# A third expert's fold is moved from the token stage to the start of the attention stage

## What was changed

`LATE` becomes (4, 5, 6). In step NG + 1 of the first stage's transfer queue, after the last group's patches are split and its `u` transposed, the two matrices of expert 4 (1 MB each) are loaded into `late_raw`, the memory of `xf` and `u`, which is now kept to the end of the kernel. `seam_fold` multiplies them into `b_z` as the first work of TensorE in the second block, and ScalarE copies the product to `w12`; the first projection waits for the copy. The gate weights' scratch moves from `xf` to the memory of `h` and `hb`, and half of `w1x`, `w2x` and all of `res` are placed in `late_raw`.

```diff
-LATE = (5, 6)
+LATE = (4, 5, 6)
...
-        patches = ExitStack()
-        xf = sb("xf", [P, 2, KT * G], F32, patches)
+        late_raw = sb("xf_u", [P, 2 * FK * D])
+        xf = late_raw[:, 0:2 * KT * G].rearrange("p (s c) -> p s c", s=2)
+        seam_loaded = sem("seam_loaded")
...
-            h = sb("h", [P, 2, 2, D], F32, pa)
-            hb = sb("hb", [P, 3, 2, D], F32, pa)
-            u = sb("u", [P, 2, 2, D], F32, pa)
+            h_hb = sb("h_hb", [P, 5 * 2 * D], F32, pa)
+            h = h_hb[:, 0:4 * D].rearrange("p (b s d) -> p b s d", b=2, s=2)
+            hb = h_hb[:, 4 * D:10 * D].rearrange("p (b s d) -> p b s d", b=3, s=2)
+            u = late_raw[:, 2 * KT * G:2 * KT * G + 4 * D].rearrange("p (b s d) -> p b s d", b=2, s=2)
...
-                flat = xf[:].rearrange("p s c -> p (s c)")[:, free[0] - size:free[0]]
+                flat = h_hb[:, free[0] - size:free[0]]
...
+                    if isinstance(k.t, int) and k.c == NG + 1:
+                        sp.wait_ge(x_lo, NG)
+                        sp.wait_ge(ut_done, NG)
+                        sp.dma_start(late_raw[:, 0:FK * D], w1t[LATE[0]]).then_inc(seam_loaded, 16)
+                        sp.dma_start(late_raw[:, FK * D:], w2[LATE[0], :, 0:FK * D]).then_inc(seam_loaded, 16)
...
-                    dve.wait_ge(x_hi, NG)
-                    dve.wait_ge(x_lo, NG)
+                    dve.wait_ge(u_done, 2 * NG)
+                    dve.wait_ge(hb_done, NG)
...
-        patches.close()
...
-            w1x, w2x = sb("w1x", [P, 2, FK * D], F32, pb_), sb("w2x", [P, 2, FK * D], F32, pb_)
+            w12x = sb("w12x", [P, 2 * FK * D], F32, pb_)
+            w1x, w2x = ([a[:, i * FK * D:(i + 1) * FK * D] for a in (late_raw, w12x)] for i in range(2))
...
+                        sp.wait_ge(late_ps, 1)
                         for i in range(2):
                             if k.c == 3:
-                                sp.dma_start(w1x[:, i, :], w1t[LATE[i]]).then_inc(wx_loaded, 16)
+                                sp.dma_start(w1x[i], w1t[LATE[1 + i]]).then_inc(wx_loaded, 16)
                             else:
-                                sp.dma_start(w2x[:, i, :], w2[LATE[i], :, 0:FK * D]).then_inc(wx_loaded, 16)
+                                sp.dma_start(w2x[i], w2[LATE[1 + i], :, 0:FK * D]).then_inc(wx_loaded, 16)
...
-                    act.wait_ge(late_ps, i + 1)
-                    A(w12[:, LATE[i], :], b_4[:], ACT.Copy).then_inc(late_out, 1)
+                    act.wait_ge(late_ps, i + 2)
+                    A(w12[:, LATE[1 + i], :], b_4[:], ACT.Copy).then_inc(late_out, 1)
+
+                act.wait_ge(late_ps, 1)
+                A(w12[:, LATE[0], :].rearrange("p (t d) -> p t d", t=FT), b_z[:, :, 0:D], ACT.Copy).then_inc(late_out, 1)
...
+                def seam_fold():
+                    pe.wait_ge(seam_loaded, 2 * 16)
+                    for part in range(FT):
+                        for f in range(FK):
+                            last = mm(b_z[:, part, 0:D], w1x[0][:, f * D + part * P:f * D + (part + 1) * P],
+                                      w2x[0][:, f * D:(f + 1) * D], start=(f == 0), stop=(f == FK - 1))
+                    last.then_inc(late_ps, 1)
+
                 def project(m):
+                    if isinstance(m.t, int) and m.c == 0:
+                        pe.wait_ge(late_out, 1)
...
-                        pe.wait_ge(late_out, 1)
+                        pe.wait_ge(late_out, 2)
                     for f in range(again * FK // 2, (again + 1) * FK // 2):
-                        last = mm(b_4[:, part * D:(part + 1) * D], w1x[:, i, f * D + part * P:f * D + (part + 1) * P],
-                                  w2x[:, i, f * D:(f + 1) * D], start=(f == 0), stop=(f == FK - 1))
+                        last = mm(b_4[:, part * D:(part + 1) * D], w1x[i][:, f * D + part * P:f * D + (part + 1) * P],
+                                  w2x[i][:, f * D:(f + 1) * D], start=(f == 0), stop=(f == FK - 1))
...
+                seam_fold()
                 run(pe, step, 0, NG + 1, 6, 48, FOLD)
...
-            res = sb("res", [P, DEPTH, 2, D], F32, pc)
+            res = late_raw.rearrange("p (b i d) -> p b i d", b=DEPTH, i=2)
```

## What the kernel has to compute

```python
def reference(x, ...):
    h = tok(x)                                  # patches @ W.T + b
    h = h + ssm(layernorm(h))                   # scan over 196 tokens
    h = h + ffn(layernorm(h))
    return h

def ffn(x):
    y1 = ln(x + mha(x))
    return ln(y1 + moe(y1))

def moe(x):                                     # E = 8, FF = 1024, D = 256
    idx = argmax(softmax(x @ wg))               # one expert for each token, with a capacity
    h = einsum('ecd,edf->ecf', disp, w1) + b1
    y = einsum('ecf,efd->ecd', h, w2) + b2
    return where(keep, gate * y[slot], 0.0)
```

## The kernel as it stood

| what | value |
|---|---|
| median of three runs | 1154.2 us |
| the profiled execution's own time | 1154.85 us |
| its span in the trace | 1153.0 us |
| granted TensorE clock, mean | 0.98 |
| TensorE products busy | 1075.9 us (93%) |
| VectorE busy | 966.9 us (84%) |
| ScalarE busy | 737.1 us (64%) |
| GpSimd busy | 753.5 us (65%) |

### Its profile

One profiled execution on the slowest core, in us unless ns is written; L12 is line 12 of the kernel. 1 busy time (PEld: TensorE's weight loads), 2 busy tenths in 40 slices (PEclk: granted clock), 3 DMA queues, 4 the chain that ended last, 5 costly groups with the idle time before them and its releaser, 6 DMA issues.

```text
span 1153.0 us, 35910 instructions
## 1 busy us (share of the span) xinstructions
PE 1075.9 (93%) x11008; PEld 1023.1 (89%) x11009; DVE 966.9 (84%) x2829; ACT 737.1 (64%) x1722; POOL 753.5 (65%) x1054
## 2 busy tenths in 40 slices
PE   3999999999999999987999999999999996799995
PEld 2999999999999999976999999999999995677774
DVE  4888888888789898973688888888888896799997
ACT  3456565656566666652777888787888872466664
POOL 3556776667767777730267677677776776278887
PEclk9999999999999999997999999999999999899998
DMA  8435555546454557324063433333333334788883
GB/s 258 172 124 157 152 167 160 173 139 199 115 163 136 178 148 234 114 86 165 12 203 122 132 123 128 122 126 126 127 128 128 128 102 169 210 280 278 276 273 109
DMA packets 97745, 182.81 MB, mean 159 GB/s; under 512 B 12352, under 2 KB 62914, under 8 KB 96355
## 3 DMA queue, kind: packets, MB, share of 16 engines
q1 hardware_dynamic: 82820, 141.02, 40.1%
q0 software_dynamic: 13264, 39.62, 9.2%
q10 hardware_dynamic: 1584, 1.20, 0.4%
HBM read 115.04 MB, written 67.80 MB: 159 GB/s over the span
## 4 chain that ended last, share of the span: by engine, by line
PE 34%; DVE 11%; issue 4%; DMA 2%; POOL 1%; SPq 1%; DVEq 1%; ACT 0%; POOLq 0%
PE b L171 12%; PE ps_v L171 6%; PE ps_z L171 6%; DVE c_z L1612 4%; DVE res L1638 4%; PE ps_v L1384 3%; PE ps_o L1312 2%; PE ps_o L1412 2%; PE b L1362 2%; DVE c_zg L1629 1%; DMA x<-x_dram 1%; PE ps_z L1351 1%; DVE c_nm L1618 1%; DVEq L88 1%; PE c_ps_y L1681 0%
## 5 line engine op out<-in xcount | busy, mean ns | idle before, releaser
L483 POOL TENSOR_TENSOR xl<-xf,xh 128x512 fp32r<-128x512 f32 x141 | 188.6, 1364 | 135.3 <-ACT xh L364 135.3
L171 PE MATMUL ps_h<-wh,xh 128*128 128x256 f32 x588 | 171.5, 292 | 21.6 <-DVE xl L646 12.7
L171 PE MATMUL ps_h<-wl,xh 128*128 128x256 f32 x588 | 167.2, 284 | 0.0
L171 PE MATMUL ps_h<-wh,xl 128*128 128x256 f32 x588 | 166.3, 283 | 0.0
L1144 POOL DMA_INDIRECT bins<-rows,slot_i x98 | 110.5, 1127 | 59.4 <-POOL slot_i L1138 40.2
L1551 POOL DMA_INDIRECT out<-res,c_idx x106 | 113.4, 1070 | 38.0 <-issue 24.8
L171 PEld LDWEIGHTS ps_h<-wh,xh 128*128 128x128 f32 x588 | 112.5, 191 | 24.8 <-DVE xl L646 12.4
L171 PE MATMUL b<-x2h,wh 128*128 128x256 f32 x392 | 119.4, 305 | 3.6 <-DVE x2l L1172 3.6
L1681 PE MATMUL c_ps_y<-w,yt 128*128 x424 | 112.9, 395 | 9.4 <-DVE c_z L1612 4.4
L171 PEld LDWEIGHTS ps_h<-wh,xl 128*128 128x128 f32 x588 | 112.7, 192 | 0.0
L171 PEld LDWEIGHTS ps_h<-wl,xh 128*128 128x128 f32 x588 | 112.1, 191 | 0.0
(11 more groups left out here) (288 smaller groups left out, 4030.4 us busy)
## 6 DMA issues: line engine op xcount, KB each, us to landing
xf<-xt SPq DMA_DIRECT2D x49, 768.0 KB, 5.2
row<-bins SPq DMA_DIRECT2D x106, 257.5 KB
h_dram<-h1b SPq DMA_DIRECT2D x49, 256.0 KB, 5.5
x_dram<-h1x SPq DMA_DIRECT2D x49, 256.0 KB, 5.5
x<-x_dram SPq DMA_DIRECT2D x98, 128.0 KB, 2.8
rows<-h_dram SPq DMA_DIRECT2D x98, 128.0 KB
w12s<-w1t SPq DMA_DIRECT2D x6, 1024.0 KB, 5.2
w12s<-w SPq DMA_DIRECT2D x8, 516.0 KB, 6.4
```

The lines of the kernel that those rows point to most:

```text
L171: last = nc.tensor.matmul(out_ps, a, b, start=(first and i == 0), stop=(i == len(terms) - 1))
L483: last = nc.gpsimd.tensor_tensor(xl[:, p, part], xf[:, p, part], xh[:, p, part].bitcast(F32), ALU.subtract)
```

## Expected

The prediction took TensorE to bound the token stage and summed -6.3 (token stage), +0.4 (tail) and +2.8 (next stage) to -3.1 us, so 1151.1 us, between 1147.8 and 1154.0.

## On the chip

New time over old: 0.9972, so close to no change.

The changed kernel takes 1151.97 us (median of 13 runs, 1150.24 to 1153.22), against 1155.33 us for the kernel before in the same comparison. The ratio is 0.9972 with a 95% interval of 0.9965 to 0.9979: 3.2 us less. The profiled execution took 1151.94 us, its span is 1150.1 us (1153.0 us before), the mean granted clock 0.986.

A forecast was written before the change was run, and what follows sets the result against it.

The forecast's parts named there:

- -6.3 in the token stage: Token stage: taking expert 4's fold out shortens it by nearly the fold's 6.8 us, forecast 6.3 us less.
- +0.4 in its tail: Token stage's tail: 2 MB of loads ahead of the last five pairs of stores, delay mostly hidden, 0.4 us allowed.
- +2.8 at the seam: Start of the next block: transposes 5.7 us late, 2.9 us returned by a warmer clock; next stage loses 2.8 us.
- took 0.5 us off for that: Token stage: the small idle share of steps without folds takes back a little, from 6.8 us to 6.3 us.
- The fold was to last 9.3 us: Seam: about 5 us of the fold at half clock, so it lasts about 9.3 us and ends near 538.6.
- 2.9 us given back: After the seam's fold: it warms the clock, so first products, transposes included, take some 2.9 us less.
- The rival that the fold would run at the half clock to its end: Seam: whole fold at half clock, 13.6 us, warms nothing; +4.1 us, 1158.3 us; chance of a slower kernel 0.09.

## Afterwards

### Why the prediction was right in sum and not in each of its steps

The prediction was 1151.1 us, 3.1 us less, as -6.3 in the token stage, +0.4 in its tail and +2.8 at the seam. Measured were 3.2 us less (ratio 0.9972, interval 0.9965 to 0.9979). The main cause is as it said: TensorE bounds the first stage (busy for all of a stretch of 60 us with folds), so taking a fold out of it shortens the stage, and the fold costs less at the seam because TensorE idles there for rows of x and because its work raises the clock for what follows. By the traces the first stage ends 6.5 us earlier and 3.6 us are paid afterwards. With the fold put back into the first stage, and everything at the seam left as it is, the kernel took 8.2 us more than the changed one by the ratios.

**The token stage, -6.3 forecast, -5.6 measured.** The fold's 32 instructions take 6.8 us at their pace, but the last transposes of `u` come 5.6 us earlier (498.27 against 503.89). In a stretch of 60 us that held folds TensorE was busy for 60.00 us and is now for 59.05: steps without a fold have waits of their own. The prediction took 0.5 us off for that; in this pair of traces it was 1.2 us, of which the windows show 0.95. The miss of 0.7 is not clear of the spread: these transposes came between 497.86 and 499.14 us in the five kernels without the fold there, and between 502.74 and 505.88 in the three with it.

**The tail, +0.4 forecast, -0.9 measured: the wrong sign.** The prediction said that 2 MB of loads ahead of the stores would hold back buffers and cost 0.4 us. They do hold them back, and that costs more than it said: ScalarE waits 3.7 us for a store to `x_dram`, TensorE then waits 1.2 us for VectorE ahead of the gate weights' transposes, and the way from the start of the tail's fold to the issue of x grows by 1.7 us (13.3 against 11.6). What it did not see is worth more. GpSimd's add into `h1b` waits 11.3 us for a store. In the kernel before it ran beside VectorE's last split (the subtraction into `sl`, which TensorE's last outputs need), and the split took 1.78 us; now the add comes later and the split takes 0.69 us. TensorE waits 1.6 us for it and not 2.8 us, and its clock stays at 1.00 in the last outputs, where it was 0.50 from 514 to 516 us before: they start 1.1 us earlier and take 2.9 us, not 4.5. So 2.6 us are gained and 1.7 given back. With the two loads of the folded expert issued three steps later and nothing else changed, the split took 1.78 us again and the kernel 1153.77 us, 1.4 us more by the ratios, though the intervals overlap. The Trainium skill, "SBUF — State Buffer", section "Who interferes with whom", says that a VectorE instruction with two inputs in SBUF contends with a GpSimd instruction that reads SBUF, and that the order of issue decides which of the two blocks. The trace agrees: with the later loads the add starts at 506.10 and the split at 506.14, and the split takes 1.1 us longer than alone.

**The seam, +2.8 forecast, +2.4 measured.** The fold was to last 9.3 us and end 5.7 us after the rows of x used to be ready, with 2.9 us given back. It lasted 9.14 us, the transposes came 5.3 us late against the stage's own start, and 3.0 us came back by the second group. Both halves were tried alone. With 14 of the 16 products cut, the way from the issue of x to the second group's transposes was 3.6 us shorter in the trace, with the first products at the old half clock; the kernel as a whole took only 0.9 us less by the ratios (0.9964 against 0.9972, the intervals overlap), so the times do not show the whole of this price. With ten throwaway products in the gap of the kernel before, 1.6 us were gained (ratio 0.9986, 0.9976 to 0.9995), and the clock at the first group's products was 1.00 and no longer 0.50. The Trainium skill, "TensorE: Matmul & The Clock Gate", section "What's actually happening", says that the throttled state is the default and that activity releases it; the trace agrees, with 0.50 in the fold's first part and 1.00 from 528 on. The rival that the fold would run at the half clock to its end, for 13.6 us, and warm nothing fell with these windows.

**Behind the seam, nothing forecast, +1.2 measured.** In the attention stage the eighth group's transposes wait for their rows of x for 2.06 us, 0.83 us before; the rows stand in the queue behind 2 MB of other weights, the second matrices of experts 5 and 6. With those weights issued 40 steps later the wait was gone in the trace, yet the kernel took 1151.6 us (ratio 0.9973, 0.9962 to 0.9984), no less than with them. In the five traces with these weights in their old place and the fold, or a part of it, at the seam the wait was 1.5 to 2.7 us; in the kernel before it was 0.83 us, and 1.38 us with throwaway products. Why the wait is longer with the fold, and whether the 1.2 us lie in every execution, is open.

The price of the seam as a whole was also timed: with the fold in the token stage as well as at the seam the kernel took 1159.92 us (ratio 1.0043, 1.0028 to 1.0059), so the seam is not free. At their face these 5.0 us would ask for a gain of 8.2 us in the first stage, more than the 6.8 us of the fold's own products; only the lower end of the interval, 3.2 us, comes near the terms above (-0.9, +2.4 and +1.2), so how the result divides among them is known to no better than some 2 us. With the seam's fold run twice it took 1160.87 us (1.0040, 1.0025 to 1.0055), 7.9 us more than the changed kernel, so that what is added to its length is paid in full. In this pair of traces the forecast sum came out because the misses nearly cancel: 0.7 too much in the token stage, 1.3 too dear in the tail, 0.4 too dear at the seam, 1.2 us not seen. That they do is luck; no term of the prediction foresaw it.

### What to carry to other kernels

Work moved from a stage where an engine is always busy into a gap of the same engine is free only as far as the gap reaches; the rest is paid there, and at the clock that the idle time has left. Count what the moved work does to the clock of the products behind it as a term of its own: here throwaway products in the gap gained 1.6 us by themselves. A transfer put ahead of stores changes when other engines get their buffers, and so which instructions run side by side; read the pairs of VectorE and GpSimd rows there before giving the delay a sign.

### What the runs showed of the hardware that was not expected

VectorE's last split of the token stage, 128x512, took 0.69 us alone and 1.78 us when a GpSimd add of 1.26 us had begun 0.03 or 0.04 us before it; so it was in all eight traces, 0.69 us in five and 1.78 us in three.

At the end of the token stage of the changed kernel TensorE had no work from 516.5 to 517.7 us and was then busy through a stretch of 2 us, mostly with products of 8 or 10 columns (L884 to L892). The clock was at 0.50 in the next stretch (the rows give start and end, length, busy us and instructions of PE, PEld, DVE, ACT and POOL, then clock, DMA share and GB/s):

```profile
518.00:520.00 2.00, 2.00 (x21) 2.00 (x19) 0.18 (x1) 0.70 (x2) 0.00 (x0) 0.99 0.00 0
520.00:522.00 2.00, 0.77 (x5) 0.67 (x4) 1.13 (x6) 0.22 (x1) 0.00 (x0) 0.50 0.00 0
```

In the kernel before the same products followed the tail's fold without such a pause. The last of them ended at 527.3 us, and the clock was 0.78 from 527 to 528 and 0.50 from 528 on. After the wait of 2.76 us for the split, on the other hand, it was still 0.97 from 512 to 514, and 0.50 only from 514 on. What in TensorE's work decides this was not tried.
